# Three x loads ahead of the first adjacency load, chains without a wait for a later x, and a first group normalised by two engines

## The chip, the cores and the metric

The kernel runs on one core of a Trainium2 chip. The metric is the device time of one execution in microseconds (us). Several executions are timed, and their median is given. A separate execution is recorded by the profiler, and all times of single instructions come from it.

The engines are named as the profile names them: PE is TensorE (matmuls and transposes), DVE is VectorE, ACT is ScalarE, POOL is GpSimd, and SP is SyncE, which here only issues transfers.

## The reference, cut to what matters

There are 64 graphs of 128 nodes with 128 features each, all float32. Two layers follow each other, each with a residual:

```
# layer 1, on h = layernorm(x)          (no gain, no bias)
v, q, k = relu(h @ Wv + bv), relu(h @ Wq + bq), relu(h @ Wk + bk)
att = softmax((q @ k.T) * adj - 9e15 * (1 - adj), axis=2)
x = x + relu((att @ v) @ Wo + bo)
# layer 2, on h = layernorm(x): two of eight experts for each graph
logits = mean over nodes(h) @ Wr + br       # softmax, capacity, softmax, top 2
y[e] = gelu(h @ W1[e] + b1[e]) @ W2[e] + b2[e]
x = x + layernorm(h + sum of weight * y[e]) * gamma + beta
```

The change touches only the start of layer 1: loading x and adj, the first layer norms, and the transposed biases bq, bk, bv and b1.

## The kernel before, in words

The program is written engine by engine, with semaphores between the engines. All of x and adj fits in the core's memory (`x_res`, and `adj_res`, which the profile calls `b2bc`). The 64 graphs are worked in 16 groups of four (`G = 4`), and one tile of a group is 128 x 512.

Layer 1 is a software pipeline. Each engine runs a function `step(s)` for s = -3, -2, ... , and in one step it works on several groups at different stages. Each engine takes its instructions strictly in the order in which they are written, so a wait in front of one instruction holds everything behind it on that engine. For group g the stages are:

- DVE, step g-3: four `bn_stats` of the group (line 616, helper `x_stats`).
- DVE, step g-2: four `bn_aggr` (L707), `var_eps` and `neg_mean` (L712, L714), and, after ACT's first guess of the inverse root (L495, L498), a Newton step in three instructions (L632, L635, L639) that gives `rstd`. The semaphore `ln_chain` links these instructions, and `ln_ready` tells that `rstd` is there.
- POOL, step g-1: four `tensor_scalar` instructions (L353, `normalise`) write the normalised graphs to `xl_res` and raise `xn_ready`.
- PE, step g: four transposes (L945) into a bank of the accumulator memory. ACT copies that bank to `xlT_res` (L485), and PE projects it with wq, wk and wv (L998). ACT applies bias and relu (L452). Scores, masking, softmax and the product with v follow in the next two steps.
- POOL also makes the negative mask from adj (L378) and adds it to the scores (L363). DVE multiplies the scores by adj (L676).

ACT takes the guess for group g+2 after the copies of the same step. In the steps before the first group there are no copies. ACT's order at the start is therefore: guess for group 0, guess for group 1, copy of group 0's transposes, relu of q.

In front of the aggregation of a chain DVE waits, in the same place, for the x of the next group, whose first `bn_stats` is written between `bn_aggr` and `var_eps`:

```
if live(s + 3):
    dve.wait_ge(x_in[s + 3], 16)
```

SP issues the loads of x and adj one after another on one queue, in the order x0, x1, adj0, wo, bo, x2, adj1, x3, adj2 and so on (L255, L259, L265, L266). POOL issues wq, wk and wv (L347), ACT the four small transfers of the bias rows (L447, L448).

PE begins with fillers: matmuls of a constant tile, 128 x 256 wide, whose result nobody reads (`keep_busy`, L931). `WARM[0]` is 9, the number of fillers at the very start. Then PE transposes the bias rows (L938), DVE copies them out (`bias_columns`, L604 and L605), and PE waits for that copy (`cols_ready`) and for all three projection weights (`qkv_w_in`) before its first step.

Layer 2 runs after the routing, from about 147 us on, and its code is not touched.

Of the kernel before, what the change touches and what calls it, by code (L numbers as in the profile page):

```python
# [27 lines left out]
G = 4  # L28
# [6 lines left out]
WARM = (9, 11, 4, 2, 1, 1)  # L35
# [28 lines left out]
def build(nc, x, adj, Wv, bv, Wk, bk, Wq, bq, Wo, bo, Wr, br, W1, b1, W2, b2, gamma, beta, out):  # L64
# [12 lines left out]
    def is_last(g):  # L77
        return g == GROUPS - 1
# [14 lines left out]
    with ctx:  # L93
# [6 lines left out]
        def sem(name):  # L100
# [83 lines left out]
            sem("ln_chain"), sem("log_ready"), sem("guess_ready"), sem("ln_ready"))  # L184
        xn_ready, xnT_in_psum, xnT_ready = sem("xn_ready"), sem("xnT_in_psum"), sem("xnT_ready")
# [63 lines left out]
        def _(sp):  # L249
# [12 lines left out]
            for g in range(2):  # L262
                load_x(g)
# [3 lines left out]
            for g in range(2, GROUPS):  # L267
                load_x(g)
                load_adj(g - 1)
# [66 lines left out]
        def _(pool):  # L336
# [12 lines left out]
            def normalise(g, par, ln, ready):  # L349

                for j in range(G):
                    n = ln * G + j
                    op = nc.gpsimd.tensor_scalar(graph(xl_res, g * G + j), graph(x_res, g * G + j),  # L353
                                                 neg_mean[:, par, n:n + 1], rstd[:, par, n:n + 1],
                                                 ALU.add, ALU.mult)
                op.then_inc(ready, 1)

            def step(s):
                g = s - 1
                if live(g) and not is_last(g):  # L360
                    pool.wait_ge(scores_masked, g + 1)
                    pool.wait_ge(neg_mask_ready, g + 1)
                    nc.gpsimd.tensor_tensor(score[:, :], score[:, :], neg_mask[:, :],  # L363
                                            ALU.add).then_inc(score_ready, 1)
                g = s + 1
                if live(g):
                    pool.wait_ge(ln_ready, g + 1)
                    normalise(g, g % 2, 0, xn_ready)
                g = s - 3
                if live(g) and not is_last(g):  # L370
                    pool.wait_ge(ln_ready, g + 6)
                    pool.wait_ge(xnT_in_psum, g + 1)
                    normalise(g, (g + 1) % 2, 1, xl_ready)
                g = s
                if live(g):
                    pool.wait_ge(adj_in[g], 16)
                    wait(pool, score_ready, g)
                    nc.gpsimd.tensor_scalar(neg_mask[:, :], group(adj_res, g), -1.0, NEG,  # L378
                                            ALU.add, ALU.mult).then_inc(neg_mask_ready, 1)
# [220 lines left out]
        def _(dve):  # L600
# [8 lines left out]
            def step(s):  # L609
                par, odd = s % 2, (s + 1) % 2  # L610

                def x_stats(js):
                    g = s + 3
                    if live(g):
                        for j in js:
# [53 lines left out]
                if s == -1:  # L669
                    bias_columns()  # L670
# [27 lines left out]
                if live(s + 3):  # L698
                    dve.wait_ge(x_in[s + 3], 16)
# [9 lines left out]
                x_stats((0,))  # L709
# [6 lines left out]
                x_stats((1,))  # L716
                g = s - 1
                x_stats((2, 3))
# [8 lines left out]
                refine(2)  # L727
                if is_last(s - 3):
# [198 lines left out]
        def _(pe):  # L927
            def keep_busy(dst, times):

                for _ in range(times):  # L930
# [4 lines left out]
            keep_busy(b_p, WARM[0])  # L935
# [3 lines left out]
                                ident[0:NROWS, 0:NROWS]).then_inc(cols_in_psum, 1)  # L939
            pe.wait_ge(cols_ready, 2)  # L940
# [17 lines left out]
            def step(s):  # L958
                g = s
                if live(g):  # L960
                    pe.wait_ge(xn_ready, g + 1)
                    wait(pe, xlT_ready, g - 4)
                    transposes(b_t, group(xl_res, g), xnT_in_psum)
# [50 lines left out]
            keep_busy(b_p, WARM[1])  # L1014
# [20 lines left out]
            keep_busy(b_p, WARM[2])  # L1035
# [9 lines left out]
            keep_busy(b_p, WARM[3])  # L1045
# [4 lines left out]
            keep_busy(b_p, WARM[4])  # L1050
# [92 lines left out]
```

## Time and profile before

| | us |
|---|---|
| median of 3 runs | 275.3 |
| lowest and highest run | 274.43 and 276.23 |
| the profiled execution's own time | 275.11 |
| its span, first to last instruction | 273.2 |

In the profile a row of the timeline reads: start, duration, engine, line, operation, output<-input, count, and in brackets how long the engine was idle before and what released it. The chain of waits is the chain of work that ended last, followed back from the last instruction. Landing times are from the issue of a transfer to its semaphore.

### The profile page before, as it was taken

The page shows a single profiled execution, that of the slowest core. Times are in us where ns is not written, and L with a number is a line of the kernel's source. Part 1 is how long each engine was busy: PE and PEld are TensorE (multiplying, and loading weights), DVE is VectorE, ACT ScalarE, POOL GpSimd, SP SyncE. Part 2 cuts the span into 40 slices and gives each one's busy share as a digit, 9 for nine tenths or more (in the row PEclk, how much of TensorE's full clock was granted, in tenths as well). Part 3 has the DMA queues.
Part 4 walks back from the last instruction along what each step waited for, and adds up shares of the span by engine and source line. Part 5 has one row for each costly group of instructions (what it writes and reads, how often), then busy time and mean ns, then how long its engine had stood idle before and what let it go on. Part 6 is the DMA issues. An engine that isn't in the chain of part 4 may idle for free.

```text
span 273.2 us, 6998 instructions
## 1 busy us (share of the span) xinstructions
PE 251.9 (92%) x1784; PEld 216.0 (79%) x1785; DVE 186.5 (68%) x825; ACT 204.1 (75%) x658; POOL 195.6 (72%) x288
## 2 busy tenths in 40 slices
PE   8799999999999999997789999999999999999950
PEld 6367676666777777675668999999999999999950
DVE  3557878888888877778844666556656565656666
ACT  2368888888888898877141768888888888888891
POOL 4555787788888888643400545999999999999972
PEclk9999999999999999999957999999999999999995
DMA  5999982000000000000001433344444353545214
GB/s 162 294 290 291 250 254 72 1 0 4 1 0 2 0 1 5 0 2 0 1 1 57 143 117 107 107 145 145 154 153 155 134 163 124 152 148 162 85 39 115
DMA packets 39070, 27.58 MB, mean 101 GB/s; under 512 B 2427, under 2 KB 36566, under 8 KB 39046
## 3 DMA queue, kind: packets, MB, share of 16 engines
q1 hardware_dynamic: 38912, 27.12, 34.3%
q0 software_dynamic: 96, 0.20, 0.2%
q8 instruction: 8, 0.13, 0.2%
q14 instruction: 16, 0.13, 0.2%
q10 hardware_dynamic: 38, 0.01, 0.0%
HBM read 14.90 MB, written 4.23 MB: 70 GB/s over the span
## 4 chain that ended last, share of the span: by engine, by line
PE 65%; ACT 17%; DVE 7%; issue 5%; DMA 2%; POOL 1%; SPq 1%; DVEq 0%; ACTq 0%
ACT prob L460 9%; PE bank_q L1079 6%; PE bank_k L1079 6%; PE bank_p L1079 5%; PE bank_t L1090 5%; PE bank_y L1079 5%; PE bank_v L1090 5%; PE bank_s L1090 5%; PE bank_w L1090 5%; PE bank_q L998 5%; PE bank_k L998 5%; PE bank_y L953 5%; ACT rel L470 4%; PE bank_p L945 3%; PE bank_t L945 3%
## 5 line engine op out<-in xcount | busy, mean ns | idle before, releaser
L353 POOL TENSOR_SCALAR xl_res<-x_res,neg_mean,rstd 128x128 f32<-128x128 f32 x124 | 61.0, 504 | 23.5 <-DVE rstd L639 23.5
L422 POOL TENSOR_TENSOR xl_res<-xl_res,b2bc 128x512 f32<-128x512 f32 x15 | 19.1, 1272 | 18.2 <-DMA b2bc<-bias_scratch 18.2
L566 ACT ACTIVATE xl_res<-xl_res,neg_mr,rstd (+1 forms) x62 | 27.7, 513 | 2.6 <-DVE neg_mr L903 2.6
L363 POOL TENSOR_TENSOR score<-score,neg_mask 128x512 f32<-128x512 f32 x15 | 19.1, 1273 | 14.6 <-DVE score L676 14.6
L558 ACT ACTIVATE hT<-bank_k,w_pick 128x128 f32<-128x128 f32 x64 | 18.2, 368 | 10.2 <-PE bank_k L1079 10.2
L558 ACT ACTIVATE hT<-bank_p,w_pick 128x128 f32<-128x128 f32 x64 | 18.3, 369 | 9.7 <-PE bank_p L1079 9.7
L460 ACT ACTIVATE prob<-score,neg_max 128x128 f32<-128x128 f32 x64 | 25.0, 413 | 0.5 <-DVE neg_max L656 0.5
L558 ACT ACTIVATE hT<-bank_q,w_pick 128x128 f32<-128x128 f32 x64 | 18.3, 372 | 8.3 <-PE bank_q L1079 8.3
L945 PEld LDWEIGHTS bank_t<-ident,xl_res 128*128 128x128 f32 x128 | 14.7, 140 | 11.3 <-POOL xl_res L353 5.3
L953 PEld LDWEIGHTS bank_y<-vw,probT 128*128 128x128 f32 x128 | 16.6, 191 | 8.6 <-issue 6.7
L849 DVE SCALAR_TENSOR_TENSOR xl_res<-bank_v,w_bc,xl_res 128x128 f32<-128x128 f32 x32 | 10.7, 335 | 18.4 <-PE bank_v L1090 18.3
L470 ACT ACTIVATE rel<-bank_y,rden 128x128 f32<-128x128 f32 x64 | 18.2, 367 | 3.6 <-DVE rden L704 1.5
L849 DVE SCALAR_TENSOR_TENSOR xl_res<-bank_t,w_bc,xl_res 128x128 f32<-128x128 f32 x32 | 11.0, 342 | 14.5 <-PE bank_t L1090 14.5
L945 PE MATMUL bank_t<-ident,xl_res 128*128 128x128 f32 x128 | 19.8, 277 | 1.1 <-POOL xl_res L353 0.7
L390 POOL TENSOR_TENSOR x_res<-x_res,beta_bc 128x512 f32<-128x512 f32 x16 | 20.4, 1275 | 0.0
L394 POOL TENSOR_TENSOR x_res<-x_res,xl_res 128x512 f32<-128x512 f32 x15 | 19.0, 1268 | 1.2
L386 POOL TENSOR_TENSOR xl_res<-xl_res,gamma_bc 128x512 f32<-128x512 f32 x15 | 19.1, 1271 | 0.7 <-ACT xl_res L566 0.7
L558 ACT ACTIVATE hT<-bank_y,w_pick 128x128 f32<-128x128 f32 x64 | 18.3, 384 | 1.2 <-PE bank_y L1079 1.2
L931 PE MATMUL bank_p<-ones 128*128 128x256 f32 x54 | 18.1, 501 | 1.2 <-POOL ones L338 1.2
L820 DVE COPY w_pick<-w_sb 128x258 f32 x66 | 18.2, 318 | 1.2 <-issue 1.2
L854 DVE BATCH_NORM_STATS2 stats<-xl_res 128x6 f32<-128x128 f32 x64 | 18.3, 286 | 0.6
L676 DVE TENSOR_TENSOR score<-bank_s,b2bc 128x512 f32<-128x512 f32 x16 | 11.1, 692 | 10.8 <-issue 7.8
(141 smaller groups left out, 728.0 us busy)
## 6 DMA issues: line engine op xcount, KB each, us to landing
w_pick<-w_sb SPq DMA_DIRECT2D x62, 129.0 KB, 2.0
x_res<-in_x SPq DMA_DIRECT2D x16, 256.0 KB, 5.6
b2bc<-in_adj SPq DMA_DIRECT2D x16, 256.0 KB, 5.5
b2bc<-bias_scratch SPq DMA_DIRECT2D x15, 256.0 KB, 3.5
out<-x_res SPq DMA_DIRECT2D x15, 256.0 KB, 3.4
w_sb<-in_L_ffn_W SPq DMA_DIRECT2D x1, 1024.0 KB, 6.9
out<-x_res SPq DMA_DIRECT2D x2, 128.0 KB, 1.8
wq_sb<-in_L_gnn_Wq POOLq DMA_DIRECT2D x1, 64.0 KB, 3.8
```

The costliest lines, as they stand in the source:

```text
L353: op = nc.gpsimd.tensor_scalar(graph(xl_res, g * G + j), graph(x_res, g * G + j), neg_mean[:, par, n:n + 1], rstd[:, par, n:n + 1], ALU.ad ...
L390: nc.gpsimd.tensor_tensor(by_graph(group(x_res, g)), by_graph(group(x_res, g)), repeat(beta_bc[:, :], G), ALU.add).then_inc(shifted, 1)
L460: last = nc.scalar.activation(prob[:, j * P:(j + 1) * P], score[:, j * P:(j + 1) * P], ACT.Exp, bias=neg_max[:, par, j:j + 1], accum_out=d ...
L470: last = nc.scalar.activation(rel[:, j * D:(j + 1) * D], b_y[:, j * D:(j + 1) * D], ACT.Relu, scale=rden[:, par, j:j + 1])
L558: last = nc.scalar.activation(hT[:, j, at:at + P], h_banks[j][:, at:at + P], ACT.Gelu, bias=w1_pick[:, j, k, FF + f:FF + f + 1])
L566: last = nc.scalar.activation(graph(xl_res, g * G + j), graph(xl_res, g * G + j), ACT.Identity, scale=rstd[:, at, j:j + 1], bias=neg_mr[:, ...
L849: vec.scalar_tensor_tensor(graph(xl_res, b), by[:, at:at + D], w_bc[:, k, bass.ds(b, 1)], graph(xl_res, b), ALU.mult, ALU.add).then_inc((z ...
L945: op = nc.tensor.transpose(dst[:, j * P:(j + 1) * P], src[:, j * P:(j + 1) * P], ident[:, :])
L953: op = nc.tensor.matmul(dst[:, cut], left[:, cut], right[:, cut] if right.shape[-1] == GD else right, start=True, stop=True)
L998: nc.tensor.matmul(dst[:, :], w[:, :], group(xlT_res, s), start=True, stop=True).then_inc(done, 1)
L1079: op = nc.tensor.matmul(h_banks[j][:, at:at + P], w1_pick[:, j, k, f * P:(f + 1) * P], graph(xlT_res, b), start=True, stop=True)
L1090: op = nc.tensor.matmul(y_banks[j][:, k * D:(k + 1) * D], hT[:, j, (k * FC + f) * P:(k * FC + f + 1) * P], w2_sb[:, bass.ds(at[k] + f * D, ...
```

## The change: what it does

1. SP issues x0, x1 and x2 before adj0. After wo and bo it goes on with x3, adj1, x4, adj2, up to x15, adj13, adj14, adj15.
2. DVE no longer waits for the next group's x ahead of `bn_aggr`. The wait stands in `x_stats`, ahead of the first `bn_stats` of that group.
3. In the three steps before the first group DVE takes the four `bn_stats` of the next group behind the whole chain, no longer between its instructions. From step 0 on their places are as before.
4. `bias_columns` moves on DVE from the start of step -1 into step -2, behind the chain of group 0. On PE the nine fillers become four ahead of the bias transpose and four behind it (`WARM_START`). The other filler counts are the same, with their places in the list moved by one.
5. DVE normalises graphs 0 and 1 of group 0, POOL graphs 2 and 3. PE waits for both (`first_xn_ready`, `xn_ready`).

```diff
@@ -32,7 +32,8 @@
 CHAIN1 = 4
 STORE_LAG = 5
 
-WARM = (9, 11, 4, 2, 1, 1)
+WARM = (11, 4, 2, 1, 1)
+WARM_START = (4, 4)
 CAPACITY_FACTOR = 1.25
 
 
...
@@ -259,14 +261,15 @@
                 sp.dma_start(by_graph(group(adj_res, g)),
                              adj_v[:, bass.ds(g * G, G), :]).then_inc(adj_in[g], 16)
 
-            for g in range(2):
+            for g in range(3):
                 load_x(g)
             load_adj(0)
             sp.dma_start(wo_sb[:, :], Wo).then_inc(wo_in, 16)
             sp.dma_start(bo_bc[:, :], bo.unsqueeze(0).broadcast_to([P, D])).then_inc(wo_in, 16)
-            for g in range(2, GROUPS):
+            for g in range(3, GROUPS):
                 load_x(g)
-                load_adj(g - 1)
+                load_adj(g - 2)
+            load_adj(GROUPS - 2)
             load_adj(GROUPS - 1)
             sp.dma_start(wr_sb[:, :], Wr).then_inc(late_w_in, 16)
             sp.dma_start(br_bc[:, :], br.unsqueeze(0).broadcast_to([GRAPHS, E])).then_inc(late_w_in, 16)
@@ -346,9 +349,9 @@
             for dst, src in ((wq_sb, Wq), (wk_sb, Wk), (wv_sb, Wv)):
                 pool.dma_start(dst[:, :], src).then_inc(qkv_w_in, 16)
 
-            def normalise(g, par, ln, ready):
-
-                for j in range(G):
+            def normalise(g, par, ln, ready, first=0):
+
+                for j in range(first, G):
                     n = ln * G + j
                     op = nc.gpsimd.tensor_scalar(graph(xl_res, g * G + j), graph(x_res, g * G + j),
                                                  neg_mean[:, par, n:n + 1], rstd[:, par, n:n + 1],
@@ -365,7 +368,7 @@
                 g = s + 1
                 if live(g):
                     pool.wait_ge(ln_ready, g + 1)
-                    normalise(g, g % 2, 0, xn_ready)
+                    normalise(g, g % 2, 0, xn_ready, G // 2 if g == 0 else 0)
                 g = s - 3
                 if live(g) and not is_last(g):
                     pool.wait_ge(ln_ready, g + 6)
@@ -612,6 +615,8 @@
                 def x_stats(js):
                     g = s + 3
                     if live(g):
+                        if js[0] == 0:
+                            dve.wait_ge(x_in[g], 16)
                         for j in js:
                             op = nc.vector.bn_stats(stats[:, odd, j, :], graph(x_res, g * G + j))
                             if j == G - 1:
@@ -666,8 +671,6 @@
                     op.then_inc(stats2_done, 1)
 
                 draining = s >= GROUPS
-                if s == -1:
-                    bias_columns()
                 g = s - 1
                 if live(g):
                     dve.wait_ge(adj_in[g], 16)
@@ -695,8 +698,6 @@
                     dve.wait_ge(stats2_done, s - 2)
                 if chained(s):
                     wait(dve, xl_ready, s - 4)
-                if live(s + 3):
-                    dve.wait_ge(x_in[s + 3], 16)
                 g = s - 2
                 if live(g):
                     wait(dve, rel_ready, g - 1)
@@ -706,16 +707,19 @@
                     for j in range(lo, hi):
                         op = nc.vector.bn_aggr(mv[:, par, j, :], stats[:, par, j, :])
                     op.then_inc(ln_chain, 1)
-                x_stats((0,))
+                if s >= 0:
+                    x_stats((0,))
                 if chained(s):
                     dve.wait_ge(ln_chain, CHAIN1 * (s + 2) + 1)
                     nc.vector.tensor_scalar(var_eps[:, lo:hi], mv[:, par, lo:hi, 1], LN_EPS, None,
                                             ALU.add).then_inc(ln_chain, 1)
                     nc.vector.tensor_scalar(neg_mean[:, par, lo:hi], mv[:, par, lo:hi, 0], -1.0,
                                             None, ALU.mult)
-                x_stats((1,))
+                if s >= 0:
+                    x_stats((1, 2, 3))
+                elif s == -3:
+                    x_stats((0, 1, 2, 3))
                 g = s - 1
-                x_stats((2, 3))
                 if not draining or is_last(s - 2):
                     mean_sums(s - 5)
                 if is_last(s - 2):
@@ -725,6 +729,16 @@
                     row_max(score_ready, g + 1)
                 refine(1)
                 refine(2)
+                if s == -2:
+                    dve.wait_ge(ln_ready, 1)
+                    for j in range(G // 2):
+                        op = nc.vector.tensor_scalar(graph(xl_res, j), graph(x_res, j),
+                                                     neg_mean[:, 0, j:j + 1], rstd[:, 0, j:j + 1],
+                                                     ALU.add, ALU.mult)
+                    op.then_inc(first_xn_ready, 1)
+                    bias_columns()
+                if -3 < s < 0:
+                    x_stats((0, 1, 2, 3))
                 if is_last(s - 3):
                     g = s - 3
                     dve.wait_ge(ln_ready, s + 3)
@@ -932,11 +946,12 @@
                                      stop=True)
 
             pe.wait_ge(const_ready, 1)
-            keep_busy(b_p, WARM[0])
+            keep_busy(b_p, WARM_START[0])
             pe.wait_ge(ident_ready, 1)
             pe.wait_ge(rows_in, 16 * 4)
             nc.tensor.transpose(b_t[:, 0:NROWS], bias_rows[:, :],
                                 ident[0:NROWS, 0:NROWS]).then_inc(cols_in_psum, 1)
+            keep_busy(b_p, WARM_START[1])
             pe.wait_ge(cols_ready, 2)
             pe.wait_ge(qkv_w_in, 16 * 3)
 
@@ -958,6 +973,8 @@
             def step(s):
                 g = s
                 if live(g):
+                    if g == 0:
+                        pe.wait_ge(first_xn_ready, 1)
                     pe.wait_ge(xn_ready, g + 1)
                     wait(pe, xlT_ready, g - 4)
                     transposes(b_t, group(xl_res, g), xnT_in_psum)
...
```

The first place is DVE's start, up to the chain of group 2. Before:

```order
L707 BN_AGGR mv<-stats 128x2 [waits x_in1,stats1_done]
L707 BN_AGGR mv<-stats 128x2 x3
L616 BN_STATS stats<-x_res 128x6
L712 TENSOR_SCALAR var_eps<-mv 128x4 [waits ln_chain]
L714 TENSOR_SCALAR neg_mean<-mv 128x4
L616 BN_STATS stats<-x_res 128x6 x3
L632 TENSOR_TENSOR newton_t<-rough 128x4 [waits guess_ready]
L635 SCALAR_TENSOR_TENSOR newton_t<-newton_t,var_eps 128x4 [waits ln_chain]
L639 SCALAR_TENSOR_TENSOR rstd<-newton_t,rough 128x4 [waits ln_chain]
L604 COPY bias_cols<-bank_t 128x3 [waits cols_in_psum]
L605 COPY w_sb<-bank_t 128x8x2
L707 BN_AGGR mv<-stats 128x2 [waits x_in2,stats1_done]
```

Now:

```order
L708 BN_AGGR mv<-stats 128x2 [waits stats1_done]
L708 BN_AGGR mv<-stats 128x2 x3
L714 TENSOR_SCALAR var_eps<-mv 128x4 [waits ln_chain]
L716 TENSOR_SCALAR neg_mean<-mv 128x4
L637 TENSOR_TENSOR newton_t<-rough 128x4 [waits guess_ready]
L640 SCALAR_TENSOR_TENSOR newton_t<-newton_t,var_eps 128x4 [waits ln_chain]
L644 SCALAR_TENSOR_TENSOR rstd<-newton_t,rough 128x4 [waits ln_chain]
L735 TENSOR_SCALAR xl_res<-x_res,neg_mean,rstd 128x128 [waits ln_ready]
L735 TENSOR_SCALAR xl_res<-x_res,neg_mean,rstd 128x128
L607 COPY bias_cols<-bank_t 128x3 [waits cols_in_psum]
L608 COPY w_sb<-bank_t 128x8x2
L621 BN_STATS stats<-x_res 128x6 [waits x_in1]
```

The first aggregation lost its wait for x1. The two `tensor_scalar` into `xl_res` and the two copies of the bias columns now stand ahead of group 1's statistics. Behind the last row follow group 1's other three `bn_stats`, its aggregation without a wait for x2, its chain, and only then group 2's statistics with the wait for x2.

The second place is PE's start, up to the transposes of group 0. Before:

```order
L931 MATMUL bank_p<-ones 128x256 [waits const_ready]
L931 MATMUL bank_p<-ones 128x256 x8
L938 MATMUL bank_t<-ident,bias_rows 128x19 [waits rows_in,ident_ready]
L945 MATMUL bank_t<-ident,xl_res 128x128 [waits xn_ready,qkv_w_in,cols_ready]
L945 MATMUL bank_t<-ident,xl_res 128x128 x3
```

Now:

```order
L945 MATMUL bank_p<-ones 128x256 [waits const_ready]
L945 MATMUL bank_p<-ones 128x256 x3
L952 MATMUL bank_t<-ident,bias_rows 128x19 [waits rows_in,ident_ready]
L945 MATMUL bank_p<-ones 128x256 x4
L960 MATMUL bank_t<-ident,xl_res 128x128 [waits first_xn_ready,xn_ready,qkv_w_in,cols_ready]
L960 MATMUL bank_t<-ident,xl_res 128x128 x3
```

The bias transpose stands behind four fillers in place of nine, four more stand behind it, and the first transpose of group 0 has one more semaphore to wait for.

## Rows read from the trace of the kernel before

**Rows 1.** The page: busy time by engine; granted TensorE clock in 40 slices, in tenths.

```profile
PE 251.9 (92%) x1784; PEld 216.0 (79%) x1785; DVE 186.5 (68%) x825; ACT 204.1 (75%) x658; POOL 195.6 (72%) x288
...
PEclk9999999999999999999957999999999999999995
```

**Rows 2.** The chain of waits from 3 to 36 us: start, duration, what.

```profile
3.31 5.88 DMA x_res<-in_x
9.28 0.38 DVE mv L707 x4
...
9.94 0.21 ACT log_var L495
...
10.29 0.59 ACT xlT_res L485
10.92 1.12 PE bank_q L998 x2
...
14.20 0.91 PE bank_s L953 x8
...
26.12 1.66 ACT prob L460 x8
```

**Rows 3.** The timeline of DVE and POOL, 3.7 to 11.2 us.

```profile
3.72 0.87 DVE L616 BATCH_NORM_STATS2 stats<-x_res 128x6 f32<-128x128 f32 x4 [3.72 <-DMA x_res<-in_x]
4.66 0.38 DVE L707 BATCH_NORM_AGGREGATE mv<-stats 128x2 f32<-128x6 f32 x4
...
6.23 0.16 DVE L639 SCALAR_TENSOR_TENSOR rstd<-newton_t,rough 128x4 f32<-128x4 f32 x1
6.51 1.74 POOL L353 TENSOR_SCALAR xl_res<-x_res,neg_mean,rstd 128x128 f32<-128x128 f32 x4 [3.06 <-DVE rstd L639]
...
8.43 0.16 DVE L604 COPY bias_cols<-bank_t 128x3 f32<-128x3 f32 x1 [2.03 <-PE bank_t L938]
8.51 0.17 DVE L605 COPY w_sb<-bank_t 128x16 f32<-128x16 f32 x1
...
10.85 0.16 DVE L639 SCALAR_TENSOR_TENSOR rstd<-newton_t,rough 128x4 f32<-128x4 f32 x1
```

**Rows 4.** The timeline of PE, fillers and first transposes, from narrow windows.

```profile
1.22 0.80 PE L931 MATMUL bank_p<-ones 128*128 128x256 f32 x1 [1.22 <-POOL ones L338]
...
3.52 1.06 PE L931 MATMUL bank_p<-ones 128*128 128x256 f32 x2
3.94 0.63 PE L931 MATMUL bank_p<-ones 128*128 128x256 f32 x1
...
7.20 0.60 PE L931 MATMUL bank_p<-ones 128*128 128x256 f32 x2
7.42 0.59 PE L931 MATMUL bank_p<-ones 128*128 128x256 f32 x2
...
8.16 0.23 PE L938 MATMUL bank_t<-ident,bias_rows 19*128 19x19 f32 x1
8.73 0.66 PE L945 MATMUL bank_t<-ident,xl_res 128*128 128x128 f32 x4 [0.34 <-DVE w_sb L605]
```

**Rows 5.** Landing of the first adj load, issued at 1.75 us.

```profile
DMA to landing us min/median/max: 5.3/5.3/5.3
```

**Rows 6.** The transfers by line, 1 to 9 us: the last of POOL's weights (issued at 2.91 us).

```profile
wv_sb<-in_L_gnn_Wv POOLq DMA_DIRECT2D x1, 64.0 KB, 5.0
```

**Rows 7.** Queue q10, which carries the bias rows: 1 to 9 us, then 4 to 4.5 us.

```profile
q10 hardware_dynamic: 38, 0.01, 1.0%
...
q10 hardware_dynamic: 9, 0.00, 4.9%
```

**Rows 8.** DVE and POOL side by side around 132 us, and DVE with POOL idle.

```profile
132.55 1.26 POOL L390 TENSOR_TENSOR x_res<-x_res,beta_bc 128x512 f32<-128x512 f32 x1
132.63 2.04 DVE L733 TENSOR_SCALAR xl_res<-x_res,neg_mean,rstd 128x128 f32<-128x128 f32 x4
...
268.63 0.60 DVE L908 TENSOR_SCALAR xl_res<-xl_res,rstd,neg_mr 128x128 f32<-128x128 f32 x2
```

More of the change, by code:

```diff
@@ L184, in build @@
             sem("ln_chain"), sem("log_ready"), sem("guess_ready"), sem("ln_ready"))
+        first_xn_ready = sem("first_xn_ready")
         xn_ready, xnT_in_psum, xnT_ready = sem("xn_ready"), sem("xnT_in_psum"), sem("xnT_ready")
@@ L1013, in _ @@
                 step(s)
-            keep_busy(b_p, WARM[1])
+            keep_busy(b_p, WARM[0])
             step(GROUPS + 2)
@@ L1034, in _ @@
                              start=True, stop=True).then_inc(route_pe, 1)
-            keep_busy(b_p, WARM[2])
+            keep_busy(b_p, WARM[1])
             def spread(dst, lo, step):
@@ L1044, in _ @@
             spread(b_w, TOP, 14)
-            keep_busy(b_p, WARM[3])
+            keep_busy(b_p, WARM[2])
             spread(b_t, 0, 18)
@@ L1049, in _ @@
                                 ident[0:GRAPHS, 0:GRAPHS]).then_inc(route_pe, 1)
-            keep_busy(b_p, WARM[4])
+            keep_busy(b_p, WARM[3])
             pe.wait_ge(route_dve, 22)
```

## The prediction

> **What bounds the kernel now.** I read the page first. PE is busy for 92% of the span and no other engine for more than 75% [rows 1], but the change touches only the first microseconds. So I read the chain of waits there. It runs through a DMA, the load of x2, until 9.19 us; then DVE aggregates group 1 (9.28), ACT takes the logarithm for its guess (9.94), ACT copies group 0's transposes (10.29), and PE projects from 10.92 on and is without a break until the scores end at 15.1 [rows 2]. The reader is to see that ACT's copy for group 0 hangs on group 1's chain, although it needs nothing of it: ACT's order has the guess in front of the copy. PE had finished the transposes at 8.73 + 0.66 = 9.39 [rows 4]. Further on, no DMA stands in the chain; it alternates between PE and ACT, as at 26.12 [rows 2]. So what the start gains or loses moves the whole rest and is neither taken up nor enlarged.
>
> The timelines of DVE, POOL and PE give the start in detail. DVE had group 0's `rstd` at 6.39 and then stood idle for 2.03 us, until the bias transpose, which PE ran behind nine fillers, at 8.16. After the bias columns it waited for x2 [rows 3, 4].
>
> **The wait for x1** ahead of the first aggregation is gone. That aggregation began at 4.66, 0.07 behind the last statistics (3.72 + 0.87 = 4.59) [rows 3]. The wait cost at most those 0.07, an ordinary step from one instruction to the next. I count 0. One `bn_stats` less between aggregation and `var_eps` may give up to 0.05 in each of the two early chains; this is the size of an ordinary gap on DVE, and I put 0.05 in for both together.
>
> **VectorE's half of group 0.** Two `tensor_scalar` of 128x128 are added on DVE in front of everything that follows. With POOL idle such a pair took 0.60 [rows 8]. But POOL starts its own share within 0.12 us of `rstd` (6.39 to 6.51, [rows 3]), and the same instruction on DVE beside a POOL instruction behaved otherwise: four took 2.04, where two pairs would be at most 1.20, and a POOL instruction of 1.26 had begun 0.08 earlier [rows 8]. So DVE stood most of that POOL instruction. POOL's normalise takes 1.74 / 4 = 0.435 each [rows 3]. DVE's pair thus costs 0.60 if it never waits, 1.03 if it waits for one of POOL's two, and 1.47 if it waits for both. I take 1.03: DVE starts first, and POOL's first instruction comes between DVE's two. DVE is through at 6.39 + 0.04 + 1.03 = 7.46 (7.03 to 7.90).
> The Trainium skill (SBUF — State Buffer, section "Who interferes with whom") has this as an exclusive lock that whoever begins first holds for the whole instruction, POOL too. The row at 132.6 agrees as to DVE. By that rule the pair costs 1.03 or more; without it 0.60, and the gain below would be 1.1 and not 0.7.
>
> **Bias columns and group 1's chain on DVE.** The two copies took 0.25 (8.43 to 8.68, [rows 3]): 7.71. Group 1's four statistics, formerly hidden inside group 0's chain, now stand in the open for 0.87 [rows 3]: 8.58. With the step of 0.07 the aggregation begins at 8.65, where before it began at 9.28 [rows 2]: **0.63 earlier**. From there to ACT's copy it was 10.29 - 9.28 = 1.01 [rows 2]. The copy comes at about 9.6, with the 0.05 from above **0.7 earlier**. The bounds: 1.1 earlier if DVE never waits for POOL, 0.2 if it waits twice.
>
> **The order of the loads.** x2 takes the place of adj0, which was issued at 1.75 and landed 5.3 later, at 7.05 [rows 5]. Group 1's chain waits for it no more; its statistics are due on DVE behind that chain, after 10 us. So the earlier x2 is worth nothing of its own once the wait is gone; with the old order it would be there at 9.19 and still be early enough. adj0 and adj1 land one slot of 0.9 later, adj0 at about 8 to 9.2; it is first read by POOL behind group 1's normalise, which cannot end before 10.3 + 1.7 = 12. Cost 0. Should that cover go, each 0.9 would delay the mask of group 0 and nothing before it.
>
> **Statistics of group 2 behind group 1's chain.** `rstd` of group 1 ended at 11.01, 0.72 after the copy's start [rows 2, 3]; so now at about 10.3. The four statistics (0.87), the aggregation (0.38) and `var_eps` follow until about 11.8. ACT wants `var_eps` of group 2 only behind the relu of q. That follows the first projection, which ended at 10.92 + 1.12 = 12.04 and will at 11.3, and a relu of this shape takes at least what the copy of 128x512 takes, 0.59 [rows 2]: 11.9. Slack is 0.1. If it is missed, relu of k is late by as much, with the transposes of group 1 beside it on PE. Cost 0, at most 0.1.
>
> **PE's start.** Four fillers are eight passes, 0.43 apart (3.52 to 3.94), from 1.22 on: PE is free at about 4.4 [rows 4]. The bias rows travel on a queue of 38 packets, whose last nine lie between 4 and 4.5 [rows 7]; their semaphore can come at 4.6 to 5.4. So PE idles 0.2 to 1.0, transposes in 0.23 and has eight more passes. Passes were 0.43 apart until 6.5 and 0.22 from 7.20 on [rows 4]: the two clock levels, 1.2 and 2.4 GHz, although the page's granted clock reads 9 tenths or more from the first slice [rows 1]. With the rise where it was, the second four end at 7.7 to 8.0; with no rise at 5.4 + 3.4 = 8.8. The last projection weight lands at 2.91 + 5.0 = 7.91 [rows 6]. POOL's half is ready at 6.51 + 0.87 = 7.38, or 8.0 if it waits for DVE's pair. So the transposes begin at 8.0 to 8.8 and end at 8.7 to 9.5. ACT's copy at 9.6 hides that.
>
> **The sum** is 0.7 off the copy, off PE's first projection, and off the end. The profiled execution took 275.11, which becomes 274.4. The median of the runs is 0.2 above it; against it the forecast is **274.6**.
>
> **Rivals.**
> - *The weights or a late POOL half take the place of x2's wait, and nothing is gained.* For it: SP now puts adj0 in front of wo, so more bytes lie around wv's transfer, and one slot of 0.9 would bring wv to 8.8. Then the transposes end at 8.8 + 0.66 = 9.5 and the copy is at 9.7, still a gain of 0.6. It takes 1.5 of lateness (9.4) to eat all. Against: up to adj0 the same bytes are queued. This also holds the case that the pair of DVE waits twice and more. Time 275.1 to 275.5. Chance 0.14.
> - *The clock does not rise in time, and the kernel is slower.* Before, PE ran fillers without a gap from 1.22, and the spacing halved only near 6.9, 5.6 us later [rows 4]. Now there is a gap at 4.4 in which PE waits for a DMA. If the rise is put off, the second fillers end at 8.8, the transposes take about 1.1 and end at 9.9, the copy is at 10.1 (gain 0.2), and the projections and scores, 4.2 us of PE without a break from 10.92 to 15.1 [rows 2], take up to twice as long. The price is 0 to 4.2, so the time is 275.1 to 279.3. It is slower by over 1% if the clock stays low for more than about 6 us from the first projection on. Against: fillers and transposes fill 5.4 to 9.9 nearly without a gap, and before, PE kept the high level through an idle 1.5 us (9.39 to 10.92). The Trainium skill (TensorE: Matmul & The Clock Gate, section "HAM oscillation — how this bites in real kernels") tells of kernels in which waits for DMA between short bursts send PE back to half rate; no row here shows a fall at such a gap. Chance 0.12, of it 0.05 for over 1%.
> - *More than 1% faster.* 2.75 us would have to come from the start. The first projection could move from 10.92 to no earlier than the weights (7.91) plus transposes, copy and steps (0.66 + 0.2 + 0.63) = 9.4, which is 1.5. Only an effect outside the start could do it. Chance 0.04.
> - The forecast itself, a gain of 0.2 to 1.1, has 0.70.
>
> **Range and chances.** Faster or slower by over 1% (2.75 us) is what a measurement of this kernel can tell from no change. The forecast's own range is 274.1 to 275.1 against the median. Runs of one kernel differ by 0.9 both ways from their median (274.43 to 276.23), of which half may stay in a median of three, so it is 273.6 to 275.6. To take in most of the other two cases I go to 276.8 above, and to 273.3 below for the early end. Faster 0.05 (the third rival and a little scatter), slower 0.07 (the cold case and scatter), within 1% 0.88.
>
> **What would show it.** In the profile after: group 1's first aggregation on DVE near 8.65; DVE's pair between 6.43 and 7.5, with one of its two instructions as long as a POOL instruction; ACT's first copy near 9.6 and PE's first projection near 10.2; no DMA wait on DVE after x0's; filler passes 0.22 apart before the transposes of group 0, and projection passes 0.43 apart. All later pieces of the chain should lie 0.7 earlier, as the piece at 26.12. I am wrong if PE stands idle for weights in front of its first transposes, if the projections' passes are 0.86 apart, or if the shift at 10 us is not the shift at the end.

## The result, and the profile after

| | before | changed |
|---|---|---|
| median of 20 runs, us | 276.39 | 274.27 |
| lowest and highest | 274.43 and 281.49 | 271.95 and 278.09 |
| profiled execution, span | 275.11, 273.2 | 273.42, 271.5 |
| PE's first projection begins | 10.92 | 9.44 |

The ratio is 0.992, with a 95% interval of 0.9895 to 0.9944, that is a gain of 1.5 to 2.9 us: the changed kernel is faster by 0.8%. Runs more than 1.5% above the fastest of their kernel are in the medians of the table and not in the ratio. The result is inside 1%, as forecast, but the gain in microseconds is larger than the 0.7 of the sum: 1.48 at the start in the profile, 1.7 in the span, 2.1 between the medians. The median of three runs that the forecast stood on, 275.3, was itself 1.1 below the median of twenty.

The chain of waits of the changed kernel (start, duration, what), to set beside [rows 2]:

```profile
0.71 2.89 DMA x_res<-in_x
3.62 0.88 DVE stats L621 x4
...
6.22 0.66 DVE xl_res L735 x2
7.03 0.79 DVE stats L621 x4
7.84 0.39 DVE mv L708 x4
...
8.46 0.21 ACT log_var L498
8.81 0.59 ACT xlT_res L488
9.44 1.13 PE bank_q L1015 x2
...
24.64 1.67 ACT prob L463 x8
...
121.35 1.34 ACT prob L463 x7
```

x2 has left the chain. It is now x0, DVE's work and ACT's guess from end to end. The piece at 26.12 in [rows 2] is at 24.64, and the last exponentials in the chain were before at

```profile
122.84 1.34 ACT prob L460 x7
```

and are at 121.35 now: 1.48 and 1.49 earlier. What the start gained is kept to the end of layer 1. The timeline of DVE and POOL, which answers to [rows 3]:

```profile
6.02 0.16 DVE L644 SCALAR_TENSOR_TENSOR rstd<-newton_t,rough 128x4 f32<-128x4 f32 x1
6.22 0.66 DVE L735 TENSOR_SCALAR xl_res<-x_res,neg_mean,rstd 128x128 f32<-128x128 f32 x2
6.30 0.94 POOL L356 TENSOR_SCALAR xl_res<-x_res,neg_mean,rstd 128x128 f32<-128x128 f32 x2 [2.85 <-DVE rstd L644]
6.80 0.15 DVE L607 COPY bias_cols<-bank_t 128x3 f32<-128x3 f32 x1
6.87 0.16 DVE L608 COPY w_sb<-bank_t 128x16 f32<-128x16 f32 x1
6.95 0.85 DVE L621 BATCH_NORM_STATS2 stats<-x_res 128x6 f32<-128x128 f32 x4
```

DVE's two idle stretches of 2.03 and 0.60 us, for the bias transpose and for x2, are gone. The pair took 0.66 beside POOL, and the statistics began at 6.95, where the forecast had 7.71.

### The profile page after: what moved, and what is told of

It is laid out like the page before. It is cut to its first block, busy times and chain, and to the rows that moved or that the text cites. A ratio compares the mean times of both kernels' runs of the same rounds, so it can differ in the third digit from the quotient of the medians.

```text
span 271.5 us, 6991 instructions
## 1 busy us (share of the span) xinstructions
PE 250.8 (92%) x1782; PEld 214.9 (79%) x1783; DVE 187.6 (69%) x827; ACT 204.0 (75%) x658; POOL 194.6 (72%) x286
## 4 chain that ended last, share of the span: by engine, by line
PE 66%; ACT 18%; DVE 8%; issue 5%; DMA 1%; POOL 1%; ACTq 0%; DVEq 0%
ACT prob L463 9%; PE bank_q L1096 6%; PE bank_k L1096 6%; PE bank_p L1096 5%; PE bank_t L1107 5%; PE bank_w L1107 5%; PE bank_y L1096 5%; PE bank_s L1107 5%; PE bank_v L1107 5%; PE bank_q L1015 5%; PE bank_k L1015 5%; PE bank_y L968 5%; ACT rel L473 4%; PE bank_p L960 3%; PE bank_t L960 3%
## 5 line engine op out<-in xcount | busy, mean ns | idle before, releaser
L356 POOL TENSOR_SCALAR xl_res<-x_res,neg_mean,rstd 128x128 f32<-128x128 f32 x122 | 60.3, 506 | 22.8 <-DVE rstd L644 22.8
L945 PE MATMUL bank_p<-ones 128*128 128x256 f32 x52 | 17.3, 491 | 1.2 <-POOL ones L341 1.2
L968 PE MATMUL bank_y<-vw,probT 128*128 128x128 f32 x128 | 17.1, 276 | 1.4 <-ACT probT L493 1.4
```

The costliest lines, as they stand in the source:

```text
L968: op = nc.tensor.matmul(dst[:, cut], left[:, cut], right[:, cut] if right.shape[-1] == GD else right, start=True, stop=True)
```

## The experiments

Each experiment was profiled once, and nine of the twelve were not timed beyond that. The total of a single run also holds the scatter behind layer 1, shown further down. The numbers below are therefore those of the start. "Projection" is the start of PE's first projection. A "pass" is one of the two matmul records that each filler leaves.

**The old load order in the changed kernel.**

```diff
-            for g in range(3):
+            for g in range(2):
                 load_x(g)
             load_adj(0)
...
-            for g in range(3, GROUPS):
+            for g in range(2, GROUPS):
                 load_x(g)
-                load_adj(g - 2)
-            load_adj(GROUPS - 2)
+                load_adj(g - 1)
```

> The changed kernel with the load order of before (x0, x1, adj0, wo, bo, x2, adj1, ...); the waits stay where the change put them. In the changed kernel DVE reads x2 first at 9.40 us. Theory (x2's wait was the thing, and moving the wait alone removes it): x2 lands at about 9.2 as before, group 1's aggregation still begins near 7.84, ACT's first copy near 8.81, the first projection near 9.44, and the rows of the later chain stand as in the changed kernel within 0.1. Rival (the early x2 is what brings the gain): the aggregation or the copy moves back by 0.5 or more.

The aggregation began at 7.58, though x2 landed at 3.3 + 6.0 = 9.3 (7.84 in the changed kernel; x0 came 0.25 earlier here): the wait for x2 is out of the chain without an earlier x2. But the copy came at 9.20 and the projection at 9.85, 0.4 later than in the changed kernel, for a reason neither theory had. PE's timeline:

```profile
5.43 1.99 PE L944 MATMUL bank_p<-ones 128*128 128x256 f32 x8
8.54 0.63 PE L959 MATMUL bank_t<-ident,xl_res 128*128 128x128 f32 x4 [1.11 <-issue]
9.85 1.13 PE L1014 MATMUL bank_q<-xlT_res,wq_sb 128*128 128x512 f32 x2 [0.69 <-ACT xlT_res L487]
```

PE idled 1.11 ahead of the transposes. The last projection weight took 5.5 to land and came at 8.4. In the three profiles with the old order it took 5.0 [rows 6], 5.5 and 6.1, in the eleven with the new one 4.5 to 5.2. So the order of SP's loads may help in a second way: `wo` and `bo` are issued 0.55 later, and POOL's weights come sooner. The two ranges overlap, and with three profiles against eleven it is a correlation.

**The old waits in the changed kernel, with x2 early.**

```diff
                     if live(g):
-                        if js[0] == 0:
-                            dve.wait_ge(x_in[g], 16)
...
                 if chained(s):
                     wait(dve, xl_ready, s - 4)
+                if live(s + 3):
+                    dve.wait_ge(x_in[s + 3], 16)
```

> The changed kernel with DVE's wait for the next group's x put back ahead of each aggregation; x2 stays in the third place of the loads. Theory (either of the two steps is enough): x2 lands near 7.1 to 7.4, ahead of 7.84, so the aggregation moves by less than 0.1 and the copy stays near 8.81. Rival (the wait itself costs, whatever the landing): 0.3 or more later.

x2 landed at 6.8 and the aggregation began at 7.81: for the aggregation, either step is enough. The projection nevertheless began at 10.73. The chain of waits says why:

```profile
1.85 3.68 DMA bias_rows<-in_L_ffn_b
...
5.67 0.26 PE bank_t L952
5.93 3.68 PE bank_p L945 x8
9.61 0.45 PE bank_t L960 x4
...
10.73 1.12 PE bank_q L1015 x2
```

The bias rows landed at 5.5, and the four fillers behind the transpose were 0.43 us a pass to the end (3.68 for eight passes; in the changed kernel's first profile the eight lie between 5.15 and 7.46). The fillers held up the transposes they were to cover for. This is the clock rival in a milder form.

**Both undone.** The edits of the two runs above together.

> The changed kernel with both the old load order and the old place of the waits; fillers, bias columns and the divided normalise stay as changed. Theory: the aggregation of group 1 falls back to 9.2 to 9.3 us, the copy to 10.2 and the first projection to 10.85, so nearly the whole 1.48 us of the start is lost again. Rival (earlier bias columns and DVE's half bring most of it): the projection begins before 10.2.

```profile
3.31 6.57 DMA x_res<-in_x
...
9.97 0.39 DVE mv L707 x4
...
10.94 0.59 ACT xlT_res L487
```

x2 landed at 9.88, the aggregation began at 9.97 and the projection at 11.57. x1 landed at 5.2 too, and group 0's `rstd` began at 6.83 instead of 6.02. I had expected 9.2 to 9.3; the transfer was 0.7 slower than in the profile of before. The whole gain of the start is lost, with bias columns and DVE's half still as changed. So these two gave nothing while x2 was waited for; and the old waits put the scatter of two transfers onto the path.

**The new load order in the kernel before.** The inverse of the first edit.

> The kernel before with the new load order alone. Theory: x2 lands near 7.2, the aggregation of group 1 then waits only for the bias columns (end 8.68) and begins at 8.7, so the copy is 0.55 earlier than before at 9.7, and PE's first projection at 10.35. The other 0.9 of the start's 1.48 needs the bias columns out of the way. Rival (the order alone gives all): the projection begins at 9.5.

The projection began at 9.68, so the order of SP's loads alone gave 1.24 of 1.48 in this execution. My number was 10.35. The difference of 0.67 is PE's clock again, and chance as far as this run shows. The nine fillers became fast near 5 us, so the bias transpose was at 7.19 instead of 8.16:

```profile
7.19 0.23 PE L939 MATMUL bank_t<-ident,bias_rows 19*128 19x19 f32 x1
8.36 0.63 PE L946 MATMUL bank_t<-ident,xl_res 128*128 128x128 f32 x4 [0.94 <-POOL xl_res L354]
9.68 1.13 PE L999 MATMUL bank_q<-xlT_res,wq_sb 128*128 128x512 f32 x2 [0.69 <-ACT xlT_res L486]
```

With POOL normalising all four graphs, PE waited 0.94 for it. That is what DVE's half is for.

**POOL normalises all four, in the changed kernel.**

```diff
-                    normalise(g, g % 2, 0, xn_ready, G // 2 if g == 0 else 0)
+                    normalise(g, g % 2, 0, xn_ready)
...
-                    dve.wait_ge(ln_ready, 1)
-                    for j in range(G // 2):
-                        op = nc.vector.tensor_scalar(graph(xl_res, j), graph(x_res, j),
-                                                     neg_mean[:, 0, j:j + 1], rstd[:, 0, j:j + 1],
-                                                     ALU.add, ALU.mult)
-                    op.then_inc(first_xn_ready, 1)
...
-                    if g == 0:
-                        pe.wait_ge(first_xn_ready, 1)
```

> The changed kernel with POOL normalising all four graphs of group 0 and nothing of it on DVE. Theory: DVE is rid of 0.66 us, so group 1's aggregation begins at 7.2 and ACT's guess near 7.8; but POOL needs 1.74, so the transposes begin at 8.1 and end at 8.7, and ACT's copy is at 8.9 instead of 8.81: within 0.15 of the changed kernel, slower rather than faster. Rival (DVE's half pays for itself clearly, as the forecast had it with its cost on DVE): the copy is later by over 0.4. Second rival: DVE's half is a net loss, the copy comes before 8.6.

The aggregation came at 7.24, as both said, and POOL was through at 8.06. The copy cannot be judged: the fillers again stayed at 0.43 a pass and held the transposes until 9.55. What is measured is that DVE's half costs DVE 0.6 us and takes 0.8 off the end of the normalise (8.06 against 7.24). Whether it pays depends on which is last, the guess or the transposes, and is settled by no run here. From the end of POOL's four to the copy it was 0.80 in the run before (8.23 to 9.03); by that step the copy would be at 8.86 with fast fillers, an estimate, and level with the 8.81 of the changed kernel.

**Nine fillers, none behind.** `WARM_START = (9, 0)` in the changed kernel.

> The changed kernel with nine fillers ahead of the bias transpose and none behind it. DVE makes the bias columns in front of group 1's statistics, so it must wait for the transpose at 8.16. Theory: bias columns at 8.43 to 8.68, statistics to 9.5, aggregation 9.5, copy 10.5, first projection 11.1: later than in the kernel before (10.92). Rival (the split of the fillers does not matter, or a clock that rose at 6.9 only because of them does): the projection stays near 9.44.

Bias transpose at 8.35, bias columns 8.62, aggregation 9.68, projection 11.28, later than in the kernel before. The theory holds: with the bias columns ahead of group 1's statistics, the split of the fillers is needed.

**A POOL instruction with two inputs in front of POOL's half.**

```diff
                     pool.wait_ge(ln_ready, g + 1)
+                    if g == 0:
+                        nc.gpsimd.tensor_tensor(score[:, :], group(x_res, 0), group(x_res, 0),
+                                                ALU.add)
```

> The changed kernel with one more POOL instruction, a tensor_tensor of 128x512 (1.27 us, result not used), in front of POOL's half of group 0. It begins some 0.08 us behind DVE's first normalise. Theory (a POOL instruction under way keeps the working part of a DVE tensor_scalar off until it ends, and only that part): DVE's first takes 0.35 as now, its second ends 0.05 to 0.1 behind the POOL instruction's end near 7.6, so the pair takes about 1.4 to 1.5 and everything behind it is 0.8 later. Rival (nothing is kept off when DVE has started first, or only at 132 us for another reason): the pair takes 0.6 to 0.7.

```profile
6.17 1.43 DVE L738 TENSOR_SCALAR xl_res<-x_res,neg_mean,rstd 128x128 f32<-128x128 f32 x2
6.22 1.04 POOL L372 TENSOR_TENSOR score<-x_res 128x512 f32<-128x512 f32 x1 [2.77 <-DVE rstd L647]
7.25 0.95 POOL L356 TENSOR_SCALAR xl_res<-x_res,neg_mean,rstd 128x128 f32<-128x128 f32 x2
```

The pair took 1.43, as the theory had it, but it was the first of the two that waited: alone it took 1.17 and ended 0.08 behind POOL's instruction, although its record begins 0.05 ahead. The Trainium skill (SBUF — State Buffer, section "Who interferes with whom") gives the pair of ports that DVE and GpSimd share to whoever issues first, for the whole instruction. The full block agrees with 1.17; who was first cannot be read from the starts of the records.

**POOL's half held until DVE's is done.** `pool.wait_ge(first_xn_ready, 1)` ahead of it.

> The changed kernel with POOL's half held until DVE's half is done, so the two do not run beside each other. Theory: DVE's pair takes 0.60 instead of 0.66, POOL's pair 0.87 instead of 0.94 and ends at 7.8; the transposes begin at 7.85 instead of 7.59 and still end ahead of ACT's guess, so the copy is within 0.1 of 8.81. Rival (they shared nothing): the pair still takes 0.66.

The pair took 0.60 and POOL's 0.89, against 0.66 and 0.94. Running beside each other costs each side 0.05 to 0.06. The copy, expected at 8.8, came at 10.38, once more behind fillers at 0.43 a pass.

**The changed kernel again.**

> The changed kernel once more, unchanged, to see what of its start repeats. So far, of seven profiles with four fillers, a gap and four more, four kept their second fillers 0.43 us apart up to 9.0 to 9.2 us and had PE's first projection at 10.7 to 11.6, three had them 0.22 apart and the projection at 9.4 to 10.2. Theory (PE's gap while it waits for the bias rows, and the clock behind it, decide whether the change gains 1.5 us or nearly 0): this profile is of one of these two kinds, the projection at 9.4 to 9.9 or at 10.6 to 11.1. Rival (9.44 is the rule and the others come from their edits): 9.4 to 9.6. Timed: 0.5% to 1.1% below the kernel before.

Projection at 9.42, again with the second fillers 0.22 apart. The median was 274.14 (12 runs) against 276.53: ratio 0.9927, interval 0.9891 to 0.9963, the same gain as before.

**Six fillers and two.** `WARM_START = (6, 2)`.

> The changed kernel with six fillers ahead of the bias transpose and two behind it, in place of four and four, so that PE is busy until about 6.5 us, when the bias rows have landed in every profile so far (4.9 to 6.3). Theory: no gap, the spacing falls to 0.22 at some point before 7.5 as in all three profiles with nine fillers in front, the second fillers end by 8.2, the transposes begin by 8.3 and the projection at 9.4 to 9.9; the median is 0 to 0.4% below the changed kernel's. Rival (the clock is chance and the gap has no part in it): second fillers 0.43 apart again in part of the runs and no lower median; that profile would show the projection after 10.2.

The bias rows had not landed when the six fillers ended, because these were fast from 4.4 on; the gap was 0.35. Projection 9.38, median 273.60: ratio 0.9904, interval 0.9867 to 0.9941. This interval overlaps that of the changed kernel widely, so a gain over four and four is not shown.

**ACT's copy first, and the wait for the weights behind the transposes.** With `WARM_START = (6, 1)`.

```diff
+                if s == 0:
+                    guess_rstd(-1)
...
-                if chained(s) and not is_last(s - 3):
+                if chained(s) and not is_last(s - 3) and s not in (-1, 0):
                     guess_rstd()
...
                     relu_of(kT, b_k, 1, k_ready)
+                if s == 0:
+                    guess_rstd()
...
-            pe.wait_ge(qkv_w_in, 16 * 3)
...
                     transposes(b_t, group(xl_res, g), xnT_in_psum)
+                    if g == 0:
+                        pe.wait_ge(qkv_w_in, 16 * 3)
```

> Six fillers and one; PE waits for the three projection weights behind the transposes of group 0 instead of ahead of them; ACT copies group 0's transposes ahead of its guess for group 1, and takes the guess for group 2 behind the relu of k. Theory (ACT's order and the weights' wait are what is left in front of the first projection): transposes at 7.3 to 7.7, copy at 8.1 to 8.5, projection at 8.7 to 9.1, that is 0.4 to 0.7 ahead of the changed kernel's best profile, and the first score on DVE at 13.0 to 13.4 instead of 13.72. Rival (group 1's chain, later by the copy, holds group 1's transposes and so the scores): the score stays at 13.7.

```profile
7.38 0.64 PE bank_t L963 x4
8.04 0.61 ACT xlT_res L488
8.78 1.10 PE bank_q L1020 x2
...
24.02 1.66 ACT prob L463 x8
```

The chain of waits is 0.66 ahead of the changed kernel at the projection, 0.62 at the first score on DVE (13.10) and at the exponentials. The two moves were not run apart. By the rows both were needed: the last weight landed at 2.9 + 5.2 = 8.1, so with the wait in its old place the transposes would have begun near 8.2, and group 1's aggregation began at 7.83, so with the guess in front the copy would have stayed near 8.8. That is an estimate.

**And POOL normalises group 2 ahead of group 0's mask.** The edits of the run above stay.

```diff
             def step(s):
+                if s == 1:
+                    pool.wait_ge(ln_ready, 3)
+                    normalise(2, 0, 0, xn_ready)
                 g = s - 1
...
-                if live(g):
+                if live(g) and s != 1:
                     pool.wait_ge(ln_ready, g + 1)
```

> As the kernel with the copy first, and POOL normalises group 2 ahead of adding group 0's mask to the scores; before, PE stood idle for this normalise (17.53 in the changed kernel). Theory: PE's transposes of group 2 begin right behind the projection of v, 0.5 to 0.6 earlier, so the first exponentials that stand in the chain come 0.9 to 1.3 ahead of the changed kernel's 24.64, at 23.3 to 23.8; the median is 0.4 to 0.8% below the changed kernel's and 1.0 to 1.6% below the kernel before. Rival (the scores of group 0 come later by POOL's order and pass it on): 24.2 or later.

The chain of waits, first of the changed kernel, which has POOL's score and normalise in it, then of this run:

```profile
14.49 1.27 POOL score L366
...
16.17 1.31 POOL xl_res L356 x3
17.53 0.66 PE bank_t L960 x4
```

```profile
15.61 0.86 PE bank_v L1023 x2
16.46 0.44 PE bank_t L966 x4
16.90 0.96 PE bank_s L974 x8
...
23.77 1.67 ACT prob L466 x8
```

PE goes from the projection of v into the transposes of group 2 at 16.46 (17.53 in the changed kernel). The exponentials are at 23.77 against 24.64, 0.87 earlier. Of that 0.62 came with the run above (24.02), so POOL's order gives 0.25. Median 272.49 (272.11 to 273.42, 6 runs): ratio 0.9857, interval 0.9815 to 0.9899. It is 1.4% below the kernel before and 0.6% below the changed kernel's median; the two intervals just overlap. Five of the six runs lie below the lowest of the twelve runs of the changed kernel timed with them (273.37), but five of its first twenty lie there too (271.95 to 272.90). So the second is shown by the chain rather than by the times.

## Why the forecast held, and where its sum missed

- **The chain** was read right: the copy hung on group 1's chain, and the start's shift passed undiminished to the end of layer 1 (1.48, then 1.49).
- **The size** was missed. The forecast's own case was a gain of 0.2 to 1.1, with 1.1 for a DVE that never waits for POOL; the start gained 1.48. That 274.6 lies within 0.4 of the measured 274.27 is luck: the median it stood on was 1.1 too low, and the gain 1.4 too small.
- **DVE's pair** was mis-sized: 1.03 in the sum, 0.66 measured, 0.60 with POOL held back, 1.43 beside a two-input instruction of POOL. The prediction's "1.03 or more" by an exclusive lock did not come out beside POOL's `tensor_scalar`. I had charged a full wait of 0.435 on top of the instruction's whole length. The runs fit a wait that holds only the working part of the DVE instruction, while its start-up passes beside POOL's: an instruction that had to wait ended 0.08 behind the end of POOL's (6.88 behind 6.80, and 7.34 behind 7.26). [rows 8] fit it too: POOL's ended at 133.81, 0.08 and three more at 0.26 each make 134.67, and DVE's four ended at 132.63 + 2.04 = 134.67. That is a reading of the rows; no run sets start-up and work apart. This is 0.37 of the miss.
- **The step from one instruction to the next** was mis-sized. I added the length of the two copies (0.25) and of the statistics (0.87) and a step of 0.07, 1.19 in all. From the pair's end at 6.88 to the aggregation at 7.84 it was 0.96, since DVE's instructions overlap at their ends. That is 0.23.
- **Group 0's own chain** ended 0.21 earlier than before (6.18 against 6.39); I had 0.05. x0 landed 0.10 earlier, by chance as far as the runs show, and the rest is the missing `bn_stats` and x1's wait. That wait I counted as 0. In the run with both steps undone DVE stood idle for 0.96 there: a wait that ties with its neighbour in one profile is not free in all.
- The forecast had 0.63 at the aggregation; 0.63 + 0.37 + 0.23 + 0.21 is the 1.44 measured there (9.28 to 7.84). The way from there to the copy was 0.97 instead of 1.01, which makes 1.48.
- **The early x2 is worth nothing once the wait is gone**: right for the aggregation (7.58 with x2 at 9.3). Perhaps wrong as a whole: a rival had the new order bring the last weight at 8.8, and it came at 7.4 to 8.2 in the eleven profiles with that order, at 7.9 to 9.0 in the three with the old one.
- **The bias rows' landing**, 4.6 to 5.4 in the forecast from their packets, was mostly later. With four fillers in front, the bias transpose began at 4.93 in two profiles and at 5.29 to 6.26 in the other six. In the changed kernel's profile group 0's transposes began at 7.59, ahead of the 8.0 to 8.8 of the forecast, as the bias rows came at the early end, the clock rose earlier than in [rows 4] and the last weight landed at 7.5. The copy hid that, as forecast.
- **The clock rival** had the wrong place and price. In four of eight profiles with four fillers, a gap and four more, the passes behind the gap stayed 0.43 apart, and the projection came at 10.7 to 11.0 (11.57 where x2 was late as well). The gain of the start is then nearly gone. Both profiles of the changed kernel itself were of the other kind; how many of its timed runs are is not known. But the projections themselves ran at full rate in every profile (1.10 to 1.13 for the first), so the price is at most 1.6 and never 4.2. In the six profiles with six or nine fillers in front, no second block or bias transpose began after 8.4.
- **PE's gap** goes with the late clock only where the clock was still low. The first two steps of the second block tell the level, here with POOL's two-input instruction, then with the old waits:

```profile
6.40 0.70 PE L948 MATMUL bank_p<-ones 128*128 128x256 f32 x2
6.72 0.59 PE L948 MATMUL bank_p<-ones 128*128 128x256 f32 x2
```

```profile
5.86 1.22 PE L945 MATMUL bank_p<-ones 128*128 128x256 f32 x2
6.45 1.06 PE L945 MATMUL bank_p<-ones 128*128 128x256 f32 x2
```

The second pass begins 0.32 behind the first in the one and 0.59 in the other. In the run with the two-input instruction, the run with the old load order and the changed kernel's second profile the block was fast from its first step, in the first of them behind 1.26 of idle time. In the changed kernel's first profile the block began slow and became fast, and PE had no gap. In the other four the block began slow behind 0.64 to 0.89 of idle time and stayed slow. That the gap is the cause is still not shown: no run removes it alone, and six fillers in front were not measurably faster than four.

- **What is still open** is why the medians differ by 2.1 and the profiles' starts by 1.5. One candidate is the kernel before: its start hangs on x1, x2 and a late weight, and the run with the old order and the old waits began its projection 0.65 later than the profile of before. The profile of before was taken once, at 275.11, in the lower part of its runs. Another is the scatter behind layer 1. Neither was separated. The interval of the ratio reaches down to a gain of 1.5, so there may be nothing to explain.

That scatter is large. From the last exponentials in layer 1's chain (about 122) to the last `rstd`, the fourteen profiles took between 143.7 and 147.5, with the same instructions in that stretch. The stretches (us, PE busy, granted clock, DMA share, GB/s) of the changed kernel, then of the run with POOL held back:

```profile
147.00:152.00 5.00, 5.00 (x37) 0.78 0.44 147
152.00:157.00 5.00, 5.00 (x47) 1.00 0.36 120
157.00:170.00 13.00, 13.00 (x118) 1.00 0.30 103
```

```profile
147.00:152.00 5.00, 4.97 (x42) 1.00 0.34 88
152.00:157.00 5.00, 2.56 (x21) 0.96 0.45 133
157.00:170.00 13.00, 13.00 (x106) 0.88 0.23 76
```

The granted clock is low at different moments, and the second kernel has it at 0.88 over 13 us of the expert stage. Its span is 4.8 longer than the changed kernel's, of which the later start makes only 1.6. A single total therefore says nothing about 1 us at the start.

## What to carry to other kernels

When a chain ties a group to the next group's load, first look for a wait that stands ahead of instructions that do not need it, and then for what stands behind it: here the statistics' wait, then the weights' wait ahead of transposes that need no weights, then a guess ahead of a copy on ACT, then a mask ahead of a normalise on POOL. Each was a place in one engine's order. Together with earlier bias columns and DVE's half they were worth 2.35 us at the start (26.12 to 23.77), and not each was tried alone. Fillers in front of a wait must not be longer than the wait at the lower clock, or they become the path.

## What the runs showed of the hardware

- PE's clock rose at very different moments after the same first filler at 1.22 us: passes became 0.22 apart after seven at the lower clock with six fillers and one, after 14 in [rows 4] and 15 with nine fillers, and in four runs not within the fillers at all. The Trainium skill (TensorE: Matmul & The Clock Gate, section "Part 1: The HAM clock gate (the "warmup" mystery)") says that the number of slow matmuls at a kernel's start differs from run to run of the same kernel; the spread here agrees.
- The granted clock on the profile's page read 9 tenths or more in the first slice while the passes were 0.43 apart. The spacing of equal matmuls is the safer sign there.
- A pair of `tensor_scalar` on DVE beside POOL cost 0.06 more with POOL's `tensor_scalar` of 0.44 to 0.50, and 0.8 more with a two-input instruction of 1.04. Length and number of inputs differ together, so which of them counts is not shown.
- The last weight on POOL's queue landed 4.5 to 5.2 us behind its issue in the eleven profiles in which SP issued `wo` and `bo` 0.55 later, and 5.0 to 6.1 us in the three others. The ranges overlap, and the cause is not shown.
